# State-space chunk: the skip and carried rows are added by VectorE in PSUM and not by an identity product on TensorE

## What was changed

TensorE leaves the identity product out; the first product of each head now starts its columns afresh. VectorE adds xD to bank 5 in place, waits until that has been written, and then gates as before. The wait for xD moves from TensorE to VectorE, and GpSimd's reuse of its buffers waits for the addition.

```diff
@@ scaled_rows (GpSimd) @@
                 pool.wait_ge(s["m_xs"], n + 1)
-                reached(pool, s["m_ie"], n - 1)
+                reached(pool, s["m_ad"], n - 1)
@@ intra (TensorE) @@
                 n = b * T + t
-                if t > 0:
-                    pe.wait_ge(s["m_yx"], b * (T - 1) + t)
-                else:
-                    pe.wait_ge(s["m_xD"], n + 1)
                 reached(pe, s["m_y4"], n)
-                pe.matmul(PS[:, 5, 0:DI], ident, xD[:, t % 2, :], start=True, stop=False)
                 pe.wait_ge(s["m_mt"], n + 1)
                 pe.wait_ge(s["m_xdt"], n + 1)
                 for h in range(H):
-                    m = pe.matmul(PS[:, 5, h * HD:(h + 1) * HD], MT[:, h, :], xdt[:, t % 2, h, :], start=False, stop=(h == H - 1))
+                    m = pe.matmul(PS[:, 5, h * HD:(h + 1) * HD], MT[:, h, :], xdt[:, t % 2, h, :], start=True, stop=True)
                 m.then_inc(s["m_ie"], 1)
@@ gated (VectorE) @@
-            def gated(n, t):
+            def gated(b, t):
+                n = b * T + t
                 dve.wait_ge(s["m_ie"], n + 1)
+                if t > 0:
+                    dve.wait_ge(s["m_yx"], b * (T - 1) + t)
+                else:
+                    dve.wait_ge(s["m_xD"], n + 1)
+                dve.tensor_tensor(PS[:, 5, 0:DI], PS[:, 5, 0:DI], xD[:, t % 2, :], ALU.add).then_inc(s["m_ad"], 1)
+                dve.wait_ge(s["m_ad"], n + 1)
                 dve.wait_ge(s["m_zs"], n + 1)
```

More of the change, by code:

```diff
@@ L229, in hybrid_block_kernel @@
             m_bn m_ag m_ve m_rs m_nm m_xn m_tr m_xf m_dp m_sp m_ex1 m_dt m_cs m_dec m_ea m_dq m_dc m_dw
-            m_db0 m_db1 m_px m_t3 m_cn m_cv m_xz m_xs m_zs m_G m_bt m_xb m_L m_mt m_xdt m_xw m_xD m_hc m_in m_y1 m_yx m_ie
+            m_db0 m_db1 m_px m_t3 m_cn m_cv m_xz m_xs m_zs m_G m_bt m_xb m_L m_mt m_xdt m_xw m_xD m_hc m_in m_y1 m_yx m_ie m_ad
             m_st m_h m_y4 m_sq m_ms m_rr m_yt m_ytc m_o m_x m_pad o_done""".split()
@@ L1881, in sequence @@
                         m_norm_half(b + 2, t - 5)
-                    gated(n, t)
+                    gated(b, t)
                     if t in (1, 2, 3) and not last:
```

## The computation

```python
def _L0_attn_b_ref(x, W_in, conv_w, conv_b, dt_bias, A_log, D, norm_w, W_out):
    ...
    def step(h, inp):
        a_t, dt_t, x_t, B_t, C_t = inp
        h = h * a_t[:, :, None, None] + (dt_t[:, :, None] * x_t)[..., None] * B_t[:, None, None, :]
        y = jnp.einsum('bhpn,bn->bhp', h, C_t)
        return (h, y)
    h0 = jnp.zeros((B, NHEADS, HEADDIM, D_STATE), x.dtype)
    _, ys = lax.scan(step, h0, (decay.transpose(1, 0, 2), dt.transpose(1, 0, 2), xs.transpose(1, 0, 2, 3), Bm.transpose(1, 0, 2), Cm.transpose(1, 0, 2)))
    y = ys.transpose(1, 0, 2, 3) + D[None, None, :, None] * xs
    y = y.reshape(B, L, D_INNER)
    y = y * jax.nn.silu(z)
    y = y * lax.rsqrt(jnp.mean(y * y, axis=-1, keepdims=True) + EPS) * norm_w
    return jnp.einsum('ble,de->bld', y, W_out)
```

## Where the time went without the edit

| what | value |
|---|---|
| median of 3 runs | 1561.36 us (1557.55 to 1563.18) |
| the profiled execution | 1556.93 us, span 1555.1 us |
| busy TensorE, its weight loads, VectorE | 93%, 77%, 73% of the span |
| busy ScalarE, GpSimd | 58%, 48% |
| 800 to 1100 us, TensorE busy | 92.97, 93.59, 94.23 us of each 100 |
| 800 to 1100 us, VectorE busy | 73.06, 70.74, 74.63 us of each 100 |
| granted clock of TensorE in the same three | 0.95, 0.95, 0.97 |

### One profiled run, no edit

The page is one execution under the profiler, slowest core; times in us unless marked ns, Lnnn a source line. Parts: engine busy times, 40 slices in busy tenths (PEclk is TensorE's granted clock), DMA queues, the critical chain, the costliest instruction groups (busy, mean ns, idle before and its releaser), DMA issues. The chain is left out here.

```text
span 1555.1 us, 28557 instructions
## 1 busy us (share of the span) xinstructions
PE 1441.1 (93%) x7836; PEld 1191.1 (77%) x7836; DVE 1128.7 (73%) x3201; ACT 902.7 (58%) x1773; POOL 753.1 (48%) x802
## 2 busy tenths in 40 slices
PE   4999999999999999977999999999998999999998
PEld 4888888887777777765887878788876777777776
DVE  5677776777777777775777776776776777777775
ACT  3555555566666666665455455455445676676665
POOL 1210000126666566653455454544565666666665
PEclk9999999999999999999999999999999999999999
DMA  6000000013132133121011101101102232232232
GB/s 173 4 1 0 0 0 0 0 56 110 56 109 109 55 108 109 57 107 55 8 49 56 41 15 55 55 1 55 56 0 69 103 124 97 89 120 103 87 115 75
DMA packets 42263, 96.44 MB, mean 62 GB/s; under 512 B 4499, under 2 KB 24394, under 8 KB 41162
## 3 DMA queue, kind: packets, MB, share of 16 engines
q1 hardware_dynamic: 37964, 92.95, 17.1%
q10 hardware_dynamic: 4222, 2.60, 0.6%
HBM read 90.68 MB, written 4.85 MB: 61 GB/s over the span
## 5 line engine op out<-in xcount | busy, mean ns | idle before, releaser
L385 POOL TENSOR_TENSOR kl<-AF,kh 128x512 fp32r<-128x512 f32 x288 | 371.6, 1291 | 235.0 <-ACT kh L673 234.9
L1510 DVE SCALAR_TENSOR_TENSOR PS<-PS,b1n,AF 128x512 f32<-128x512 f32 x256 | 193.8, 757 | 122.8 <-ACT AF L664 118.5
L288 PE MATMUL PS<-AR,w1h 128*128 128x512 f32 x576 | 235.5, 409 | 18.7 <-DVE AF L1525 17.8
L664 ACT ACTIVATE AF<-PS,b1n 128x512 f32<-128x512 f32 x288 | 197.5, 686 | 95.0 <-PE PS L290 94.9
L290 PE MATMUL PS<-AR,w1l 128*128 128x512 f32 x576 | 228.4, 396 | 0.0
L289 PE MATMUL PS<-AR,w1h 128*128 128x512 f32 x576 | 228.0, 396 | 0.0
L673 ACT ACTIVATE kh<-AF 128x512 fp32r<-128x512 f32 x288 | 181.3, 629 | 55.8 <-PE PS L290 47.5
L1525 DVE TENSOR_TENSOR AF<-PS,AF 128x512 f32<-128x512 f32 x256 | 176.8, 691 | 10.6
L288 PEld LDWEIGHTS PS<-AR,w1h 128*128 128x128 f32 x576 | 108.7, 189 | 68.0 <-DVE AF L1525 43.3
L1202 PE MATMUL PS<-wt,AF 128*128 128x256 f32 x512 | 134.5, 410 | 0.0
L288 PE MATMUL PS<-kh,w2h 128*128 128x512 f32 x288 | 122.3, 425 | 10.2 <-POOL kl L385 10.1
(11 more groups left out here) (274 smaller groups left out, 3123.9 us busy)
## 6 DMA issues: line engine op xcount, KB each, us to landing
AF<-cw_rows SPq DMA_DIRECT2D x128, 512.0 KB, 5.4
AF<-decay_rows SPq DMA_DIRECT2D x8, 2048.0 KB, 7.2
X<-in_L_attn_a_Q_dram SPq DMA_DIRECT2D x8, 512.0 KB, 3.9
out_dram<-X SPq DMA_DIRECT2D x16, 256.0 KB, 2.3
AF<-in_L_ffn_rw_dram ACTq DMA_DIRECT2D x1, 1024.0 KB
AF<-in_L_ffn_rw_dram ACTq DMA_DIRECT2D x1, 512.0 KB
cw_rows<-cwT SPq DMA_DIRECT2D x32, 16.0 KB
AF<-in_L_attn_b_W_in_dram ACTq DMA_DIRECT2D x1, 384.0 KB
```

Source lines behind the costliest of these rows:

```text
L288: pe.matmul(dst, ah, bh, start=start, stop=False)
L385: pool.tensor_tensor(gl[:, o, :], gw[:, p % 3, :], fp(gh[:, o, :]), ALU.subtract).then_inc(s["f_lo"], 1)
L664: act.activation(sil[:, o, :], PS[:, 2 * o, :], ACT.Silu, bias=b1[:, ORD[p], 0:1]).then_inc(s["f_s"], 1)
L1510: m = dve.scalar_tensor_tensor(gw[:, 0, :] if p == 0 else h, h, b1[:, ORD[p], 1:2], sil[:, o, :], ALU.add, ALU.mult)
```

## Expected

The prediction took the loop of TensorE's product, VectorE's gate and TensorE's transposes as the bound. Terms of -0.45 + 0.1 + 0.9, about +0.6 us, times 8 sequences gave +5 us: likeliest 1566 us, 1555 to 1588 in 8 of 10 cases.

## On the chip

Change in run time: +0.71%.

The changed kernel took 1570.7 us (median of 8 runs, 1568.0 to 1573.79), the kernel before beside it 1558.88 us (8 runs, 1553.68 to 1563.18): a ratio of 1.0071, 95% interval 1.0052 to 1.009. The difference of the medians is 11.8 us. The change is slower by over 0.5%.

The account below looks back on a forecast made before the run.

Parts of the forecast that it names:

- In an ordinary chunk the two operations cancel: State-space loop: product ends 0.43 us earlier on TensorE, VectorE's addition (0.42 us plus 0.06 us wait) makes gate about 0.05 us later.
- Chunks 0 and 4 give back 0.15 to 0.3 us each: Where other small products stand before the transposes, 0.15 to 0.3 us was expected back.
- Chunks 5 and 6 cost 0.45 us each: VectorE does layer-norm statistics first, so its queue makes the gate late; the addition costs its full 0.45 us each time.
- Chunks 3 and 7 neither gain nor lose: TensorE waits there for ScalarE and the taps anyway, so nothing is gained from the missing product.
- Sum of the steps, +0.6 us a sequence, +5 us in all: State-space stage: -0.45 + 0.1 + 0.9, about +0.6 us a sequence; times 8 sequences, +5 us.
- The clock as the upper end of the range only: Longer waits in chunks 3, 5 and 6 may lower TensorE's clock, some 3 us each; range's upper end.
- The stage: The change acts in the state-space stage, from about 720 to 1080 us, 64 chunks in sequence.
- The other side, 1550 us: Rival: carried-row sum leaves product's path, VectorE adds early, most chunks keep 0.2 of 0.43 us; faster by over 0.5%: 0.10.

## Afterwards

### Why the prediction was right or wrong

The main cause: TensorE spent more time at its lower clock level of 1.2 GHz, twice (1 - granted clock) times the span, 69 us against 47 us. Most of it follows a wait for the convolution between chunks 3 and 4 of each sequence. With the identity product gone, TensorE comes to this wait 0.62 us sooner and nothing shortened it: it grew from 1.86 to 2.48 us. With the product put back in chunk 3 alone, and no addition there, the wait was 1.87 us again and the kernel took 1556.93 us, 13.8 us less than the changed kernel and the same as before the change. With the same four useless products (1.73 us) put into that wait in both kernels, the distance between them fell from 11.8 to 6.2 us.

The smaller part is VectorE's gate, which comes later: 0.50 to 0.66 us in a sequence in which the clock stays up, and 0.3 us in the seventh. How the two share the loss is an estimate. From the first sequence to the last the profiled run after the change took 8.0 us more (401.2 against 393.2 us), of which about 3.8 us are the later gate in seven sequences and the other 4.2 us clock. The last sequence took 3.2 us more; the clock fell twice in it, where it had not before the change:

```profile
1160.00:1170.00 10.00, 9.05 (x56) 7.82 (x55) 7.61 (x30) 2.98 (x12) 7.92 (x12) 1.00 0.01 3
```

before and

```profile
1160.00:1170.00 10.00, 9.11 (x52) 8.12 (x50) 7.47 (x20) 3.10 (x9) 6.54 (x12) 0.83 0.00 0
```

after (the third number from the end is the granted clock), 1.7 us lost in this window and as much again from 1180 to 1200 us, at 0.89 and 0.94. So some 7.5 us are clock and some 4 us the gate. With the four products added to both kernels, their runs at an equal clock of 0.997 lie 3.6 us apart, which agrees.

What makes the clock fall longer after the change than before is only in part shown. Taking the longer wait away took the loss away, but the longer wait alone did not bring it: with both the product and the addition left out the wait was 2.43 to 2.49 us too, and the granted clock was 0.985, as before the change.

The prediction was 1566 us, with 1555 to 1588 as the range and "within 0.5%" as the likeliest outcome at 0.52. The time, 1570.7 us, lies in the range; the direction was right; the size was +11.8 us where +5 was forecast, and slower by over 0.5%, given 0.38, is what came. Its steps are judged below; 2->3 stands for the time from the first transposes of chunk 2 to those of chunk 3, and 7->0 leads to the next sequence.

- **In an ordinary chunk the two operations cancel.** Right. The product was 0.43 us of TensorE, the addition took 0.43 us of VectorE and its own write 0.03 us more; the steps 0->1 and 1->2 changed by -0.10 and -0.05 us, where about +0.05 us each was forecast.
- **Chunks 0 and 4 give back 0.15 to 0.3 us each.** Nearly right in sum: 0.36 to 0.43 us in the step 7->0 of most sequences, and 0.16 us in 3->4 where the clock stayed up.
- **Chunks 5 and 6 cost 0.45 us each.** Right in sum: the steps into them grew by 0.57 and 0.37 us. But the eight times of the sum are six: VectorE has this layer-norm work only in the first six sequences. The new wait of chunk 5 was 1.76 us, that of chunk 6 1.32 us. With the product kept on TensorE and no addition in these two chunks alone the kernel took 1560.48 us, and 0.74 us a sequence came back in these steps; the other 6 us of the gain are not in them, and the clock was higher. What raised it is not shown.
- **Chunks 3 and 7 neither gain nor lose.** Wrong for the step 2->3, which grew by 0.4 us where the clock stayed up. VectorE has no idle time between the gate of chunk 2 and the taps that the convolution waits for, so a delay there reaches chunk 3. Two parts are seen. Three softplus operations in this place took 0.86 to 0.91 us instead of 0.64 us. That comes with the missing product and not with the addition: they took 0.82 to 0.93 us with neither of the two, and 0.64 us with both. Why isn't shown. The other part is that the transposes of chunk 2 start 0.06 us behind the gate, where it was 0.20 us. In chunk 7 the wait for the convolution grew from 0.51 to 1.14 us, and the step 6->7 stayed at 5.46 us.
- **Sum of the steps, +0.6 us a sequence, +5 us in all.** Right in size for one of the first six sequences at the upper clock level: 0.50 to 0.66 us measured, with the parts distributed otherwise. That the sum came out is in part luck, as the 0.4 us of step 2->3 was not in it.
- **The clock as the upper end of the range only.** This is the term that was mis-sized. The row with 1.86 us of waiting and taps at half speed was read rightly, and longer waits were named as the danger, but the likeliest case had 0 us for it. The runs put some 7.5 us there. It came behind chunk 3 and in the last sequence; behind the waits of chunks 5 and 6, which the prediction also named, the steps showed no fall in any of the six sequences. Before the change the slow stretch was short in some sequences and long in others (the steps 3->4 took 8.6 or 10.3 us); after it, it was long in every one.
- **The stage.** It was taken to end at 1080 us; the transposes run from 742.6 to 1180.9 us. The sum used 64 chunks, so only the last sequences went unread. In the last one, where VectorE also works for the next layer, the steps took 3.2 us more than before in the two traces, with the two falls of the clock told above. What brought them on isn't shown.
- **The other side, 1550 us.** It did not come. xD left the path to the product as this rival said, and was there in time (in chunk 3 at 873.69 us, the product's end at 874.66 us), but the addition itself stands between the product and the gate. Without the addition, and so without the rows, the kernel took 1541.39 us; the addition costs all of that and more.

The Trainium skill, page "TensorE: Matmul & The Clock Gate", section "HAM oscillation — how this bites in real kernels", describes a kernel in which a wait that returns with every tile lets the clock fall each time, and puts the price at the time at the lower level times one half. This case's traces agree with the picture: behind the wait of 2.43 to 2.49 us the clock fell in all seven sequences of the changed kernel. By that rule the profiled spans hold an estimated 34.5 us after the change and 23.3 us before, (1 - 0.978) times 1566.5 and (1 - 0.985) times 1555.1, so 11 us of difference, which would be nearly all of it. The comparison above puts it lower, at some 7.5 us. Part of the difference is the end of the span, where TensorE has little to do: 0.50 from 1560 to 1566 us after the change, 0.72 from 1550 to 1555 us before.

### What to carry to other kernels

Work taken off TensorE ahead of a fixed wait only lengthens the wait, and the clock lost around a wait that returns in a loop can eat up what the work was worth: look at the granted clock behind each wait before taking work out in front of it. Keep such work there, or put useless products in; here 1.73 us of them a sequence made the kernel before 19 us faster. Moving an operation to an engine with idle time is free only where that idle time lies between the same two events; count the chunks in which that engine is the late one.

### What the runs showed of the hardware

- Equal waits did not have equal results. Behind 1.81 to 1.86 us of waiting the steps were slow in all seven sequences of the kernel before and in five of seven with both product and addition; in the kernel with the product back in chunk 3 alone, they were so in two of seven. The length of this one wait doesn't decide alone, and what else does is open.
- After 2.43 to 2.49 us of waiting the granted clock fell in every sequence, in the changed kernel and in the one without product and addition, but not for equally long: the granted clock of the span was 0.978 and 0.985.
- The two new waits of 1.76 and 1.32 us in chunks 5 and 6, a step apart, were followed by no fall in the changed kernel.
- The gain of a product removed depends on what stands behind it: worth 16.6 us in 64 chunks without the addition, and nothing with it (1570.7 against 1569.34 us).
- The kernel with the product back in chunk 3 spread over 12.5 us in ten runs (1550.73 to 1563.21), where the changed kernel spread over 6 us. The spread goes with the clock: the slowest of the ten had a granted clock of 0.983, the two fastest 0.988, and the eight runs of the changed kernel 0.976 to 0.978.
